# Attention: turning the measures and the choice with two half products each

## The edit

Each of the two products over 128 rows becomes two over 64 rows, which put the two halves into the rows of the bank where VectorE wants them; the copies out of the bank become one. The order of the search after the copy is kept by a wait on the bank's own signal.

```diff
-        freeing = sb("freeing", [1, 1])
...
                     elif name == "F mT":
                         pe.wait_ge(scores_read, UNITS * c)
-                        last = pe.matmul(bank[0:TC * H, 0:P], M[:, prv], ident[:], start=True, stop=True)
+                        for half in range(2):
+                            r = slice(L * half, L * half + L)
+                            last = pe.matmul(bank[r, 0:L], M[r, prv], ident[r, r], start=True, stop=True)
                     elif name == "F sel":
                         pe.wait_ge(chosen_made, c)
-                        last = pe.matmul(bank[0:L, 0:P], chosen[:], ident[:], start=True, stop=True)
+                        for half in range(2):
+                            r = slice(L * half, L * half + L)
+                            last = pe.matmul(bank[r, 0:L], chosen[r], ident[r, r], start=True, stop=True)
...
                     bank, done = took("F mT")
-                    own.add(dve.tensor_copy(top0[0:L, 0:L], bank[0:L, 0:L]))
-                    own.add(dve.tensor_copy(top0[L:P, 0:L], bank[0:L, L:P]))
-                    dve.tensor_copy(freeing[:], bank[0:1, 0:1]).then_inc(done, 1)
+                    dve.tensor_copy(top0[:, 0:L], bank[:, 0:L]).then_inc(done, 1)
...
                         src = top1 if r else top0
+                        if r == 0:
+                            b, n = spare_bank(c, "F mT")
+                            dve.wait_ge(emptied[b], n)
                         own.settle()
...
                     bank, done = took("F sel")
-                    own.add(dve.tensor_copy(selT[0:L], bank[0:L, 0:L]))
-                    own.add(dve.tensor_copy(selT[L:P], bank[0:L, L:P]))
-                    dve.tensor_copy(freeing[:], bank[0:1, 0:1]).then_inc(done, 1)
+                    dve.tensor_copy(selT[:], bank[:, 0:L]).then_inc(done, 1)
...
-                    own.settle()
+                    b, n = spare_bank(c, "F sel")
+                    dve.wait_ge(emptied[b], n)
                     dve.wait_ge(normed, c)
```

## The computation

```python
def _L0_attn_ref(x, Wq, bq, Wk, bk, Wv, bv, Wo, bo, sample_idx):
    ...
    QK_s = jnp.einsum('bhld,bhsd->bhls', Q, K_sample) * scale
    M = QK_s.max(axis=-1) - QK_s.mean(axis=-1)      # the measure of each query
    _, top_idx = jax.lax.top_k(M, U)                # the choice, U = 25
    ...
    out = jnp.broadcast_to(V.mean(axis=2, keepdims=True), (Bv, N_HEADS, Lv, HEAD_DIM))
    out = out.at[bi, hi, top_idx].set(out_red)
```

## Where the time went without the edit

| | |
|---|---|
| median of 3 runs | 1250.37 us (1246.21 to 1252.64) |
| the profiled execution, its own time | 1247.18 us |
| span of its profile | 1245.4 us |
| mean granted TensorE clock | 0.955 |
| busy share PE / DVE / ACT / POOL | 90% / 80% / 57% / 38% |
| attention, window 62 to 250 us (188 us): PE / DVE / ACT busy | 171.02 / 164.84 / 127.46 us |

### Profiler output for the unedited kernel

One profiled execution on the slowest core, in us unless ns is written; L12 is line 12 of the kernel. 1 busy time (PEld: TensorE's weight loads), 2 busy tenths in 40 slices (PEclk: granted clock), 3 DMA queues, 4 the chain that ended last, 5 costly groups with the idle time before them and its releaser, 6 DMA issues. The chain is left out here.

```text
span 1245.4 us, 26535 instructions
## 1 busy us (share of the span) xinstructions
PE 1120.9 (90%) x9218; PEld 846.9 (68%) x9218; DVE 1001.6 (80%) x2608; ACT 707.6 (57%) x1378; POOL 478.2 (38%) x437
## 2 busy tenths in 40 slices
PE   3799898898899839999999999999879999999996
PEld 1576666676666527777777777777557777777774
DVE  1679889989998837888888888888648888989885
ACT  1457667766766624555555555555446666665664
POOL 1022223222221316666566666656512323232232
PEclk9789999989998959999999999999979999999997
DMA  3444645455455124334333333433054444444441
GB/s 104 139 133 139 178 140 153 151 161 147 142 159 151 49 77 128 95 96 128 104 119 115 103 95 96 131 102 106 25 123 142 137 135 134 139 130 138 135 134 20
DMA packets 121269, 150.48 MB, mean 121 GB/s; under 512 B 31792, under 2 KB 74672, under 8 KB 121136
## 3 DMA queue, kind: packets, MB, share of 16 engines
q1 hardware_dynamic: 121136, 148.79, 40.2%
HBM read 113.80 MB, written 34.93 MB: 119 GB/s over the span
## 5 line engine op out<-in xcount | busy, mean ns | idle before, releaser
L906 POOL TENSOR_TENSOR hl<-hg,hh 128x512 fp32r<-128x512 f32 x176 | 235.7, 1350 | 173.0 <-ACT hh L1004 172.4
L1004 ACT CAST hh<-hg 128x512 fp32r<-128x512 f32 x256 | 158.3, 618 | 182.7 <-DVE hg L1071 182.6
L1071 DVE SCALAR_TENSOR_TENSOR hg<-psH,gs 128x512 f32<-128x512 f32 x256 | 175.1, 685 | 57.2 <-PE psH L968 51.0
L1354 ACT ACTIVATE sg<-psgate 128x512 f32<-128x512 f32 x144 | 85.8, 596 | 87.8 <-PE psup L1315 84.8
L572 ACT COPY PT<-psP 128x512 f32<-128x512 f32 x128 | 74.6, 583 | 97.8 <-PE psP L467 97.5
L1294 POOL TENSOR_TENSOR hl<-hg,hh 128x512 fp32r<-128x512 f32 x48 | 66.6, 1388 | 162.8 <-ACT hh L1361 160.7
L1400 DVE TENSOR_TENSOR tu<-sg,cwb 128x512 f32<-128x512 f32 x128 | 93.8, 733 | 40.6 <-issue 24.0
L966 PE MATMUL psH<-XTh,Winh 128*128 128x512 f32 x256 | 110.0, 430 | 0.0
L1361 ACT CAST hh<-hg 128x512 fp32r<-128x512 f32 x144 | 88.6, 615 | 31.9 <-DVE hg L1403 31.8
L975 PE MATMUL psOut<-hh,Wouth 128*128 128x512 f32 x256 | 104.1, 407 | 2.1 <-POOL hl L906 1.6
L968 PE MATMUL psH<-XTh,Winl 128*128 128x512 f32 x256 | 102.0, 398 | 0.0
(11 more groups left out here) (183 smaller groups left out, 2605.9 us busy)
## 6 DMA issues: line engine op xcount, KB each, us to landing
gs<-gate_rows SPq DMA_DIRECT2D x128, 256.0 KB, 3.9
cwb<-cw_rows SPq DMA_DIRECT2D x256, 128.0 KB, 3.0
KS<-k_parts SPq DMA_DIRECT2D x64, 200.0 KB, 4.2
QS<-q_parts SPq DMA_DIRECT2D x64, 128.0 KB, 2.7
xr<-x_rows SPq DMA_DIRECT2D x32, 256.0 KB, 2.6
k_parts<-khi SPq DMA_DIRECT2D x32, 200.0 KB, 2.5
k_parts<-klo SPq DMA_DIRECT2D x32, 200.0 KB, 2.3
xin<-in_x SPq DMA_DIRECT2D x32, 128.0 KB, 3.4
```

Of the source, the lines that this page charges most:

```text
L906: pool.tensor_tensor(hl[:, u % 4], hg[:, u % 4], hh[:, u % 4].bitcast(F32), ALU.subtract).then_inc(lo_made["gpsimd"], 1)
L1004: act.copy(hh[:, u % 4], hg[:, u % 4]).then_inc(hi_made, 1)
L1071: stt(hg[:, u % 4], psH[g % HELD][:], 0.0, gs[:, u // 2], ALU.max, ALU.mult).then_inc(gated, 1)
```

## A guess before measuring

The prediction put TensorE, not VectorE, on the attention chunk's path: 0.66 us from the last chunk plus 0 to 3 us from shorter turns gave some 2 us off, so 1248.0 us, between 1241.0 and 1253.0.

## Measured

The edit saved 0.61% of the run time.

The changed kernel took 1242.03 us, median of 5 runs (1241.95 to 1245.05), against 1250.37 us before (1246.21 to 1253.18, 5 runs): ratio 0.9939, 95% interval 0.9919 to 0.996. Timed again later, beside the kernel before, it was 1242.29 us (12 runs) against 1247.78 us (23 runs): ratio 0.9964, interval 0.9936 to 0.9992. The profiled execution took 1241.95 us.

The account below looks back on a forecast made before the run.

Parts of the forecast that it names:

- Two copies fewer on VectorE are slack: Attention stage: two copies and a signal fewer at each of two places, 0.66 us per chunk, almost all falling into slack.
- Had VectorE paced the chunk: Strongest rival: VectorE paces the attention chunk through the score buffers, so all 10 us come off, giving 1240 us.
- The last chunk shows the saving: Last attention chunk, where nothing else runs: VectorE's saving of 0.66 us shows in the time.
- The products become shorter on TensorE's path: Both turns: four 64-column passes cost the same or up to 0.1 us less; 0 to 3 us over sixteen chunks.
- The sum of some 2 us: Whole kernel: last chunk's VectorE saving plus TensorE's shorter turns, 1 to 4 us off, some 2 us.
- faster by over 0.5%: Whole kernel: outcome class for a gain above 0.5%, chance 0.19; within 0.5% had 0.74, slower 0.07.

## Review

### Why the prediction was near, and what it left out

**The main cause.** In the two profiled executions, 5.2 us apart, 3.3 us come from stretches in which TensorE is granted half its clock: three of them fell into the attention's steady chunks before the change, one after it, and each made its chunk about 1.7 us longer. 1.5 us come from the chunks themselves, 24.27 us on average before and 24.15 us after, and 0.6 us from the last two chunks, less 0.2 us lost at the start. The change's own work is thus worth about 2 us of the 8 us between the first medians. Runs at the same mean clock agree: over all chips the changed kernel averages 1241.94 us at a clock of 0.960 (3 runs) and the kernel before 1244.19 us (6 runs), and at 0.959 it is 1243.64 us (2 runs) against 1245.01 us (13 runs). Why the clock fell less often after the change is not shown.

**Two copies fewer on VectorE are slack: right.** The prediction said that the 0.66 us per chunk would fall into VectorE's wait for the residual's bank. VectorE's work per chunk fell from 21.92 to 21.39 us; with the copies changed alone the chunk stayed at 24.26 us and that wait grew from 1.23 to 1.52 us. Had VectorE paced the chunk, these copies alone would have brought some 8 us. They brought nothing that shows between runs of about equal mean clock: 1244.46 us (6 runs) against 1244.45 us (10 runs) at 0.959 to 0.961, averages whose difference is known to some 0.4 us by their scatter.

**The last chunk shows the saving: right, near in size.** Forecast were 0.66 us. With the copies alone the last two steps from residual to residual became 0.28 and 0.26 us shorter; there TensorE has less to do (busy for 18.63 and 11.07 us of these steps, against 21.67 us of a full chunk), and VectorE's row of the first of these residuals has no wait before the change.

**The products become shorter on TensorE's path: right, but at one place.** Forecast were 0 to 0.1 us at each of two places. Each turn did give 0.10 us (from its start to the scores 0.36 us before, 0.26 us after), yet a chunk shortened by 0.10 us, not by 0.20. From the turned choice to the residual 5.66 us became 5.56 us; from the turned measures to the turned choice 12.55 us stayed (188.01 to 200.56 before, 186.09 to 198.63 after), since TensorE waits there for ScalarE's exponentials and copies, which did not move. The saving counts at the choice, where the residual waits for what TensorE does from there on.

**Smaller tiles or fewer columns.** With whole products over 128 rows of 64 columns instead of 128, the odd sequences left out, the turn took the same 0.26 us and a chunk the same 24.15 us. So the gain is half the columns per pass; that there are four passes instead of two costs nothing that shows: the passes of the two halves start in pairs, 0.007 us apart.

**What was left out: the clock.** The sum of some 2 us was right as work, but the forecast treated the rest of the time as fixed. The granted clock falls from 2.4 to 1.2 GHz for about 7 us at a time, in the profile before each time between the turned choice and the residual. TensorE had waited there 0.45 us for ScalarE's copy of the values and 0.42 us for the exponentials, and in the microsecond ahead of a fall it was busy for 0.58 us. But the same two waits and the same 0.58 us stand in chunks that kept the full clock, so these rows do not show what makes the clock fall. What the forecast lacked is the spread of the kernel before: it took the median of three runs, 1250.37 us, as its time, and over 35 runs on one chip the same kernel ranged from 1243.44 to 1261.59 us, with mean granted clocks from 0.961 to 0.945. Its time at a high clock is 1244 to 1245 us, so that a forecast of 1248 us for 2 us less work assumed the clock of a middling run. The five first runs of the changed kernel all had 0.959 or 0.961. Their median of 1242.03 us lies within the range of 1241 to 1253 us, but 6 us under the 1248.0 us forecast, and the gain of 0.6% fell to the outcome "faster by over 0.5%", which had a chance of 0.19; timed again, the gain was 0.4%. That the range held owes more to its width than to the sum. The Trainium skill's page "TensorE: Matmul & The Clock Gate" (Part 1) says that the chip's look at TensorE's activity runs free of the kernel's start; the spread of one unchanged kernel agrees with that, and no run here shows the mechanism itself.

**Does the change itself keep the clock up? Open.** Runs with a mean clock of 0.957 or more were 32 of 81 for the kernel before and 13 of 17 for the changed one, 9 of 12 with the half products alone and 7 of 12 with the copies alone. That looked like the half products. But whole products of the shorter length gave 5 of 12, and the changed kernel with a small product behind each turn, more work for TensorE and not less, gave 0 of 12 with a chunk of 24.43 us. Put together by the length of a chunk at full clock, the share is 36 of 51 at 24.15 to 24.17 us, 50 of 115 at 24.25 to 24.27 us and 0 of 12 at 24.43 us. So the share may hang on how long a chunk is; the shorter whole products fit this badly, and no run changed the length of a chunk and nothing else. With TensorE's two waits ahead of the fall filled by products that nothing reads, the half-clock stretches of the profiled runs lay at another place, 4 to 6 us behind a residual, and lasted 10 to 14 us. That the filler moved them is not shown, since the profile with the shorter whole products has one of 14 us there without a filler. A filler that held the clock through the whole attention wasn't tried.

### What to carry to other kernels

Before a saving on a busy engine is counted, find the wait that ends last in each round of the loop: here an engine busy for 90% of a chunk gave nothing back, because its longest wait simply grew, while 0.10 us on the engine that ended that wait came through in full at the one of its two places that lies on the way to it. Where the granted clock varies from run to run, compare kernels at equal mean clock or chunk by chunk at full clock, and forecast from many runs of the kernel before, not from three. Equal clocks show only what a change does by its work: if it also makes the clock fall less often, that gain appears in the share of runs at a high clock and not in this comparison. A difference of medians that is larger than the work removed is a reason to look at the clock first.

### What the runs showed of the hardware

Two half products of 64 rows and 64 columns, four passes written into the two halves of the rows of one bank, took as long to the next scores as two passes of a whole product of 64 columns: 0.26 us in both. In the trace of the changed kernel the passes of the two halves start in pairs: 198.630 and 198.637 us, then 198.737 and 198.744 us. The Trainium skill's page "TensorEngine Tiling (Array Packing)" (Gotcha 1: PSUM Pressure) says that different row tiles cannot access one PSUM bank at the same time; the paired starts do not bear this out for two tiles that write different rows of one bank.

More work for TensorE does not by itself keep the clock up: a small product behind each of the two turns, which put off the next scores by 0.21 us, took the runs at a mean clock of 0.957 or more from 13 of 17 to 0 of 12. The clock fell to 1.2 GHz for about 7 us although TensorE's longest wait in the chunk ahead of each of the three falls was 0.59 us; other chunks of the same loop, with the same waits, kept the full clock.
